# Linear attention and a mixture of experts on one core: where a constant is added, and how an inner layer is rectified and split

## The edit

The constant of the quotient's denominator is added by ScalarE (`denominator`), and VectorE's step loop takes `statistics` after the two reductions. In ScalarE's step loop the casts of the expert weights stand behind the step's two copies. In the third stage ScalarE adds the bias and rectifies from PSUM in four activations of 256 columns to a float32 tile `hid`; VectorE casts that to the high half and subtracts to get the low half. Row numbers of every block have a place of their own, and VectorE no longer waits for an earlier scatter. The rings of loaded blocks and of result blocks have 6 places in place of 4. `down` makes its bias product first, in one matmul, then the products of the high half, then those of the low half.

```diff
...
     W_CHUNK = 2
-    XG = 4
+    XG = 6
     Y_LOADS = 8
...
         table_f = sb("table_f", [P, 3, NBLK])
-        yid = sb("yid", [P, XG, GPB], I32)
+        yid = sb("yid", [P, NBLK, GPB], I32)
...
             nc.gpsimd.memset(neg1[:], -1.0).then_inc(const_done, 1)
+            nc.gpsimd.memset(den_eps[:], DEN_EPS).then_inc(const_done, 1)
             nc.gpsimd.memset(ones_b[:], 1.0).then_inc(const_done, 1)
...
                     nc.gpsimd.indirect_dma_start(out=y_rows, in_=ysb[:, n % XG, g], in_offset=None,
-                                                 out_offset=bass.IndirectOffsetOnAxis(ap=yid[:, n % XG, g:g + 1], axis=0)
+                                                 out_offset=bass.IndirectOffsetOnAxis(ap=yid[:, n, g:g + 1], axis=0)
                                                  ).then_inc(y_scattered[n % XG], 16)
...
                 nc.scalar.activation(wf2[:, ec], wf2[:, ec], ACT.Copy, scale=sc[:, 13:14]).then_inc(wcast_done, 1)
+
+            def denominator(u):
+
+                par = u % 2
+                act.wait_ge(red_done, (u + 1) * TPU)
+                if u >= 2:
+                    act.wait_ge(y_done, u - 1)
+                nc.scalar.activation(rd[:, par], nd[:, par].rearrange("p a (j h) -> p a j h", j=NPL)[:, :, DH, :], ACT.Identity,
+                                     bias=den_eps[:, :]).then_inc(den_done, 1)
...
-            act.wait_ge(scale_done, 1)
-            nc.scalar.activation(b1s[:], b1T[:], ACT.Copy, scale=sc[:, 17:18]).then_inc(b1s_done, 1)
             for s in range(U):
...
                     copy_x2T(ended_by[s - 3])
-                if s < E // W_CHUNK:
-                    for e in range(s * W_CHUNK, (s + 1) * W_CHUNK):
-                        cast_weights(e)
+                denominator(s)
                 if s - 3 in ended_by:
...
                 copy_x2(s)
+                if s == 0:
+                    act.wait_ge(scale_done, 1)
+                    nc.scalar.activation(b1s[:], b1T[:], ACT.Copy, scale=sc[:, 17:18]).then_inc(b1s_done, 1)
+                if s < E // W_CHUNK:
+                    for e in range(s * W_CHUNK, (s + 1) * W_CHUNK):
+                        cast_weights(e)
                 if s - 2 in ended_by:
...
+            act.wait_ge(b1s_done, 1)
             act.wait_ge(gap_done, 1)
...
-            def hidden_high(n):
-                act.wait_ge(pre_done, n + 1)
+            PER = 13
+            regs = [act.alloc_register(name=f"act_expert{j}") for j in range(PER)]
+
+            def hidden(n):
+
+                if n % PER == 0:
+                    act.load(regs, table_i[0:1, 1, n:n + PER])
+                act.wait_ge(up_done, n + 1)
                 if n >= 2:
-                    act.wait_ge(down_done, n - 1)
-                nc.scalar.activation(hh[:, n % 2], pre[:, n % 2], ACT.Relu).then_inc(hi_done, 1)
+                    act.wait_ge(lo_done, n - 1)
+                e = act.snap(regs[n % PER], min_val=0, max_val=E - 1)
+                for c in range(HC):
+                    at = c % 2 * SLOTS
+                    ins = nc.scalar.activation(hid[:, n % 2, c], ps[:, 2 + 2 * (n % 2) + c // 2, at:at + SLOTS], ACT.Relu,
+                                               bias=b1s[:, bass.ds(e * HC + c, 1)])
+                ins.then_inc(hid_done, 1)
...
             copy_turned(1)
-            hidden_high(0)
+            hidden(0)
             copy_turned(2)
...
                 if n + 1 < NBLK:
-                    hidden_high(n + 1)
+                    hidden(n + 1)
                 copy_y(n)
...
                 ndp = nd[:, par].rearrange("p a (j h) -> p a j h", j=NPL)
-                link(nc.vector.tensor_scalar(rd[:, par], ndp[:, :, DH, :], DEN_EPS, None, ALU.add))
+                dve.wait_ge(den_done, s + 1)
                 link(nc.vector.reciprocal(rd[:, par], rd[:, par]))
...
                     multiply(s, a)
+                reduce(s, 0)
+                reduce(s, 1)
                 if s >= 1:
                     statistics(s - 1)
-                reduce(s, 0)
-                reduce(s, 1)
                 quotient(s)
...
-            PER = 13
-            regs = [dve.alloc_register(name=f"dve_expert{j}") for j in range(PER)]
-
-
-            def hidden_pre(n):
-
-                if n % PER == 0:
-                    dve.load(regs, table_i[0:1, 1, n:n + PER])
-                dve.wait_ge(up_done, n + 1)
+            def hidden_high(n):
+                dve.wait_ge(hid_done, n + 1)
                 if n >= 2:
-                    dve.wait_ge(lo_done, n - 1)
-                e = dve.snap(regs[n % PER], min_val=0, max_val=E - 1)
-                bank = 2 + 2 * (n % 2)
-                nc.vector.tensor_tensor(pre[:, n % 2], ps[:, bank:bank + 2, :].rearrange("p b (c n) -> p (b c) n", n=SLOTS),
-                                        b1s[:, bass.ds(e * HC, HC)].unsqueeze(2).broadcast_to([P, HC, SLOTS]),
-                                        ALU.add).then_inc(pre_done, 1)
+                    dve.wait_ge(down_done, n - 1)
+                nc.vector.tensor_copy(hh[:, n % 2], hid[:, n % 2]).then_inc(hi_done, 1)
...
                 dve.wait_ge(hi_done, n + 1)
-                if n >= 2:
-                    dve.wait_ge(down_done, n - 1)
-                nc.vector.scalar_tensor_tensor(out=hl[:, n % 2], in0=pre[:, n % 2], scalar=0.0, in1=hh[:, n % 2],
-                                               op0=ALU.max, op1=ALU.subtract).then_inc(lo_done, 1)
+                nc.vector.tensor_tensor(hl[:, n % 2], hid[:, n % 2], hh[:, n % 2], ALU.subtract).then_inc(lo_done, 1)
...
                 dve.wait_ge(loaded[n % XG], 16 * (n // XG + 1))
-                if n >= XG:
-                    dve.wait_ge(y_scattered[n % XG], 16 * GPB * ((n - XG) // XG + 1))
                 link(nc.vector.scalar_tensor_tensor(out=ytok[:, n % 2, :], in0=xg[:, n % XG, :, D + 1], scalar=table_f[:, 0, n:n + 1],
                                                     in1=xg[:, n % XG, :, D], op0=ALU.not_equal, op1=ALU.add))
-                nc.vector.tensor_tensor(yid[:, n % XG, :], ytok[:, n % 2, :], aside[:, n, :], ALU.max).then_inc(yid_done, 1)
-
-
-            dve.wait_ge(b1s_done, 1)
+                nc.vector.tensor_tensor(yid[:, n, :], ytok[:, n % 2, :], aside[:, n, :], ALU.max).then_inc(yid_done, 1)
+
+
             y_rows_of(0)
             y_rows_of(1)
-            hidden_pre(0)
             for n in range(NBLK):
-                if n + 1 < NBLK:
-                    hidden_pre(n + 1)
+                hidden_high(n)
                 hidden_low(n)
...
                 if n >= 2:
-                    pe.wait_ge(pre_done, n - 1)
+                    pe.wait_ge(hid_done, n - 1)
                 xh, xl = xgT[:, n % 2, 0], xgT[:, n % 2, 1]
...
                     pe.wait_ge(y_out, n - 1)
+                both = ps[:, 6 + n % 2, 0:GPB * D].rearrange("p (g d) -> p g d", g=GPB)
+                nc.tensor.matmul(both, ones3[:, :], b2p[:, bass.ds(e, 1), :].broadcast_to([3, GPB, D]), start=True, stop=False)
+                outs = [ps[:, 6 + n % 2, g * D:(g + 1) * D] for g in range(GPB)]
+                high = [(w2[:, bass.ds(e, 1), c, 0].rearrange("p a d -> p (a d)")) for c in range(HC)]
+                low = [(w2[:, bass.ds(e, 1), c, 1].rearrange("p a d -> p (a d)")) for c in range(HC)]
+                pe.wait_ge(hi_done, n + 1)
+                for g, o in enumerate(outs):
+                    for c in range(HC):
+                        h = hh[:, n % 2, c, g * P:(g + 1) * P]
+                        nc.tensor.matmul(o, h, high[c], start=False, stop=False)
+                        nc.tensor.matmul(o, h, low[c], start=False, stop=False)
                 pe.wait_ge(lo_done, n + 1)
-                outs = [ps[:, 6 + n % 2, g * D:(g + 1) * D] for g in range(GPB)]
-                for c in range(HC):
-                    wh, wl = (w2[:, bass.ds(e, 1), c, w].rearrange("p a d -> p (a d)") for w in range(2))
-                    for g, o in enumerate(outs):
-                        slots_g = slice(g * P, (g + 1) * P)
-                        nc.tensor.matmul(o, hh[:, n % 2, c, slots_g], wh, start=(c == 0 and g == 0), stop=False)
-                        nc.tensor.matmul(o, hh[:, n % 2, c, slots_g], wl, start=False, stop=False)
-                        nc.tensor.matmul(o, hl[:, n % 2, c, slots_g], wh, start=False, stop=False)
                 for g, o in enumerate(outs):
-                    ins = nc.tensor.matmul(o, ones3[:, :], b2p[:, bass.ds(e, 1), :].rearrange("p a d -> p (a d)"),
-                                           start=False, stop=(g == GPB - 1))
+                    for c in range(HC):
+                        ins = nc.tensor.matmul(o, hl[:, n % 2, c, g * P:(g + 1) * P], high[c], start=False,
+                                               stop=(g == GPB - 1 and c == HC - 1))
                 ins.then_inc(down_done, 1)
...
```

(14 more changed lines are left out.)

## The program it belongs to

```python
x = x + attn(layernorm(x))      # x: 16 sequences x 256 tokens x 128
x = x + moe(layernorm(x))

# attn: 16 heads of 8, q and k through elu + 1, running sums over the tokens of a sequence
kv = kv + kt[..., :, None] * vt[..., None, :]
ksum = ksum + kt
y = einsum('bhi,bhij->bhj', qt, kv) / (einsum('bhi,bhi->bh', qt, ksum)[..., None] + 1e-6)

# moe: 8 experts, the best two of each token
h = relu(einsum('bsd,edh->ebsh', z, W1) + b1)       # 128 -> 512
expert_out = einsum('ebsh,ehd->ebsd', h, W2) + b2   # 512 -> 128
out = einsum('bse,ebsd->bsd', routed, expert_out)   # routed: softmax of the router, two kept, rescaled
```

## Baseline

| | before |
|---|---|
| time, median of 3 runs | 440.23 us (438.25 to 440.63) |
| time of the profiled execution, its span | 439.78 us, 438.0 us |
| TensorE (PE) busy | 312.8 us (71%) |
| VectorE (DVE) busy | 324.4 us (74%) |
| ScalarE (ACT) busy | 170.0 us (39%) |
| GpSimd (POOL) busy | 261.8 us (60%) |
| 60 to 210 us (attention): PE, DVE, ACT, POOL busy | 125.0, 132.2, 47.3, 113.9 us of 150 |
| 270 to 410 us (experts): PE, DVE, ACT, POOL busy | 125.8, 104.9, 71.7, 77.0 us of 140 |
| 330 to 360 us alone: PE busy | 28.1 us of 30 |
| ACT, copy of a turned block (128x512 from PSUM), x39 | 597 ns each |
| ACT, rectify to float16 (128x1024), x39 | 1049 ns each |

### One profiled run, no edit

One profiled execution on the slowest core, in us unless ns is written; L12 is line 12 of the kernel. 1 busy time (PEld: TensorE's weight loads), 2 busy tenths in 40 slices (PEclk: granted clock), 3 DMA queues, 4 the chain that ended last, 5 costly groups with the idle time before them and its releaser, 6 DMA issues.

```text
span 438.0 us, 8095 instructions
## 1 busy us (share of the span) xinstructions
PE 312.8 (71%) x2488; PEld 243.6 (56%) x2488; DVE 324.4 (74%) x698; ACT 170.0 (39%) x346; POOL 261.8 (60%) x247
## 2 busy tenths in 40 slices
PE   0499894987888879879642205979989987989400
PEld 0388663654665656657332104868778876878400
DVE  4488967999778988999972633876777865878357
ACT  0488408650410411421304003545446553556153
POOL 1635816999537887887757750455556553656700
PEclk9999996996998998999855556999999998999955
DMA  7970000000000100000111112222222222221188
GB/s 207 319 204 2 2 0 1 0 2 0 0 0 8 36 32 17 33 26 25 43 42 38 55 43 73 63 75 75 74 75 75 77 71 69 72 69 53 43 323 257
DMA packets 24045, 29.38 MB, mean 67 GB/s; under 512 B 3803, under 2 KB 18659, under 8 KB 24006
## 3 DMA queue, kind: packets, MB, share of 16 engines
q1 hardware_dynamic: 18566, 18.99, 14.9%
q0 software_dynamic: 4544, 9.38, 6.5%
q10 hardware_dynamic: 896, 0.50, 0.5%
HBM read 16.19 MB, written 12.67 MB: 66 GB/s over the span
## 4 chain that ended last, share of the span: by engine, by line
PE 27%; DVE 22%; issue 19%; POOL 18%; DMA 7%; ACT 6%; SPq 1%; POOLq 0%; ACTq 0%; DVEq 0%
POOL y_rows L491 14%; PE ps L1066 8%; DVE nd L794 5%; PE ps L1065 4%; POOL x_rows L450 3%; DVE work L788 2%; DMA y_rows<-wraw,yid 2%; DMA qk<-y_rows 2%; ACT xs L572 2%; PE ps L1039 2%; DVE wm L721 2%; PE ps L1087 2%; PE ps L1123 1%; DVE y_s L805 1%; DVE rd L801 1%
## 5 line engine op out<-in xcount | busy, mean ns | idle before, releaser
L491 POOL DMA_INDIRECT y_rows<-wraw,yid x78 | 81.4, 1044 | 74.4 <-ACT wraw L633 61.0
L1066 PE MATMUL ps<-kvt,tri 128*128 128x384 f32 (+1 forms) x192 | 73.2, 495 | 13.8 <-DVE work L788 12.0
L420 POOL TENSOR_TENSOR kvt<-qk,v 128x1024 f32<-128x1024 f32 x32 | 67.4, 2129 | 20.3 <-DVEq L883 7.8
L450 POOL DMA_INDIRECT x_rows<-rows,pos_i x64 | 62.6, 978 | 27.7 <-issue 17.3
L966 DVE TENSOR_TENSOR wraw<-ps,b1s 128x1024 f32<-128x1024 f32 x39 | 47.8, 1224 | 22.5 <-PE ps L1216 19.6
L1230 PE MATMUL ps<-w,wraw 128*128 x312 | 55.9, 222 | 8.4 <-DVE wraw L974 8.3
L1066 PEld LDWEIGHTS ps<-kvt,tri 128*128 128x128 f32 x192 | 38.4, 207 | 35.6 <-issue 20.4
L1231 PE MATMUL ps<-w,wraw 128*128 x312 | 55.4, 222 | 0.0
L1232 PE MATMUL ps<-w,wraw 128*128 x312 | 55.4, 221 | 0.0
L1214 PE MATMUL ps<-wraw,w1h 128*128 128x256 f16 x156 | 43.3, 277 | 7.7 <-ACT wraw L621 5.8
L788 DVE TENSOR_TENSOR work<-ps,qk 128x1152 f32<-128x1152 f32 x32 | 42.4, 1352 | 7.9 <-PE ps L1070 7.6
(11 more groups left out here) (198 smaller groups left out, 648.2 us busy)
## 6 DMA issues: line engine op xcount, KB each, us to landing
wraw<-x_rows SPq DMA_DIRECT2D x39, 130.0 KB, 2.1
qk<-y_rows SPq DMA_DIRECT2D x8, 512.0 KB, 6.8
x<-in_L_attn_x_dram SPq DMA_DIRECT2D x4, 512.0 KB, 9.6
wraw<-in_L_ffn_W_dram SPq DMA_DIRECT2D x1, 2048.0 KB, 12.4
out_dram<-x SPq DMA_DIRECT2D x8, 256.0 KB, 4.5
y_rows<-wraw,yid POOLq DMA_INDIRECT x78, 2.4
x_rows<-empty SPq DMA_DIRECT2D x9, 130.0 KB, 4.5
x_rows<-rows,pos_i POOLq DMA_INDIRECT x64, 2.3
```

The source lines that it names most:

```text
L420: nc.gpsimd.tensor_tensor(kvt[:, u % RING, a].rearrange("p (j h i) -> p j h i", j=DH, i=DH), k.unsqueeze(1).broadcast_to([P, DH, H, DH]), ...
L450: nc.gpsimd.indirect_dma_start(out=x_rows, out_offset=bass.IndirectOffsetOnAxis(ap=pos_i[:, c, t:t + 1], axis=0), in_=rows[:, t, :], in_of ...
L491: nc.gpsimd.indirect_dma_start(out=y_rows, in_=ysb[:, n % XG, g], in_offset=None, out_offset=bass.IndirectOffsetOnAxis(ap=yid[:, n % XG, g ...
L1066: nc.tensor.matmul(o, tri[:, :], kv[a][:, cols], start=(a == 0), stop=True)
```

## Expected

VectorE and TensorE were taken to limit each other in attention, and TensorE to set the pace in the expert stage. 440 less 5 and 4, rounded with the smaller matmul gain, gave 431 us, range 421 to 442 us.

## Measured

Faster: a run takes 2.9% less time than it did.

The changed kernel takes 426.78 us (median of 4 executions, 426.27 to 427.56) against 440.25 us; the ratio is 0.971, 95% interval 0.968 to 0.974. The profiled execution took 426.58 us, its span is 423.8 us (438.0 before). Some executions of one and the same kernel are slower than the rest, and a ratio is taken from the others alone, so it can differ from the ratio of the medians given.

The account below looks back on a forecast made before the run.

Parts of the forecast that it names:

- 5 us gained: Attention stage: taking the constant's addition, 14.7 us over 16 steps, off VectorE gains 5 us, not all of it.
- seems to wait: Attention: the addition takes 0.18 us with GpSimd idle, 0.84 us when started within a GpSimd instruction, whose end it awaits.
- a part of the wait should move: Attention: part of the addition's wait moves to the division's last multiply, which also stretches, to 772 ns on average.
- up to about 1.5 us: Attention, steps with a group: ScalarE's normalization and copies stand before the constant and delay it by that much.
- both waits should nearly vanish: Expert stage: VectorE's 14.0 us wait for scatters and TensorE's 7.3 us wait for the low half nearly disappear.
- I count 4 us gained: Expert stage: at TensorE's dense pace 125.8 busy us take 134 of 140 us; under 2 lost to the tail.
- the high products ahead of the low half: Expert stage, TensorE: high products start before the low half is there, so the waits nearly vanish; no size of its own.
- three reasons: Expert stage, why both waits vanish: shorter VectorE chain, row numbers waiting for no scatter, high products starting before the low half.
- One matmul less a block gives about 0.05 us each, 2 us: Expert stage, TensorE: dropping one matmul per block saves about 0.05 us each, 2 us in all.
- about 2.5 us a block, still under 3.19: Expert stage: ScalarE's four activations of 384 ns, plus 597 and 384 ns, stay below TensorE's 3.19 us block pace.
- The way to a slower kernel: ScalarE activations cost 0.2 us more each, pace about 3.4 us a block, constant late: 447 us; chance of slower 0.14.
- VectorE's chain is shorter: Expert stage: VectorE's shorter chain helps both waits nearly vanish; its four instructions summed to about 2.8 us a block.

## Review

### Why the prediction was right or wrong

The forecast was 431 us; the kernel takes 426.8 us, faster by 2.9%. The direction was right, and the gain was half as large again as forecast: 5 and 4 us were counted for the two stages, and the stages gave 5.1 and 8.3 us in the traces.

The main cause of the 13.5 us is a pair of waits of VectorE that stood ahead of work others needed. In the expert stage VectorE waited 14.0 us for earlier scatters before it wrote row numbers, which made the low half late for TensorE. With that wait alone taken away (a place of its own for each block's row numbers, and rings of 6 places) the kernel took 434.05 us, where that before took 439.0 beside it, and the stage fell from 144.0 to 138.6 us. Scatters were not all of it: 2.7 of TensorE's 8.3 us of waiting for the low half fell at the block where VectorE reads 13 expert numbers into registers, and 2.3 us stayed there with the scatters' wait gone. In the attention VectorE waited 9.1 us for projected rows before its reductions. With statistics alone put after the reductions the kernel took 434.99 us, against 438.7, and the stage fell from 164.8 to 160.7 us, 4.1 of its 5.1. The rest of the expert stage's 8.3 us is the order of `down`: with the old order put back in the changed kernel the stage was 139.9 us, 4.1 more. That kernel holds the free row numbers and the rectify on ScalarE, and is 1.3 us longer in this stage than the one with the row numbers alone; 5.4 less 1.3 and 4.1 more make the 8.3 but for rounding.

Point by point:

- Attention, "5 us gained": the size is right by luck, the reason is wrong, and this step failed. The forecast credited the addition of the constant, 14.7 us of VectorE time in 16 steps. With the constant put back on VectorE in the changed kernel, the time was 428.12 us and the stage 160.6 us against 159.6. The move bought about 1 us, less than traces scatter. The forecast did not weigh the other line of that diff, the order of statistics, though the profile had its price: 9.1 us of waiting.
- Attention, the addition "seems to wait" for the end of a GpSimd instruction: right. In the trace before, 11 of the 16 additions began while an elementwise GpSimd instruction ran, and all 11 ended 36 to 49 ns after the end of such an instruction.
- Attention, "a part of the wait should move" to the division's last multiply: right in outcome, though only the smaller part of the growth is the move's. Its mean went from 762 to 1050 ns (59 to 215 us), and to 956 ns with statistics after the reductions and the casts moved, but the constant still on VectorE. The Trainium skill, "GPSIMD Engine Reference", section "Specifications", says that GpSimd's SBUF interfaces are shared with VectorE, with contention for VectorE instructions in a two-port mode or with two SBUF inputs. The trace before agrees: the addition to a float32 tile in SBUF took 181 to 2591 ns and the multiply of two SBUF tiles 620 to 1145 ns, while the multiply of PSUM by SBUF stayed within 1341 and 1359 ns.
- Attention, a delay of the constant by "up to about 1.5 us" in steps in which ScalarE normalizes a group: too small and not the only one. VectorE waited 1.9 to 2.2 us in three such steps, and 1.9 and 2.7 us in two behind the weight casts; the sum of all steps is 11.5 us, most of what the move took off.
- Experts, "both waits should nearly vanish": right. TensorE's wait ahead of `down` went from 7.3 to 0.7 us, VectorE's for scatters from 14.0 to 0.
- Experts, "I count 4 us gained": the term was too small by half; the stage gave 8.3. It took TensorE's dense pace from the busy share of 330 to 360 us, 28.1 of 30. That stretch held two late blocks (intervals of 4.04 and 4.66 us), and TensorE's waits in them, 0.61 and 1.30 us, are all of its 1.9 idle us. Counting the intervals in the same timeline would have shown 14.0 us of delay (135.2 us for 38 intervals, less 38 times 3.19).
- Experts, the high products ahead of the low half: named as one of three reasons, and never sized. With the old order in the changed kernel the time was 429.64 us, and the stage 139.9 us in place of 135.8.
- "One matmul less a block gives about 0.05 us each, 2 us": wrong, though the 431 us do not hold it (440 less 5 and 4 is 431 already). The undisturbed block takes 3.19 us before and after. The one bias product over 256 columns takes 278 ns in the trace, the two over 128 columns take 0.28 us together (9.6 us for 34 pairs).
- ScalarE "about 2.5 us a block, still under 3.19": right. The four activations take 490 ns each but overlap, 61.4 us for 39 blocks, 1.57 us a block; with the 594 ns and 385 ns of the two copies that is 2.55 us. The way to a slower kernel, in which ScalarE sets the pace at about 3.4 us a block (by its own terms, 2.5 us and four times 0.2, it is 3.3), did not come about.
- Experts, "VectorE's chain is shorter": the first of the three reasons, and it implied that the rectify on ScalarE gains by itself: not borne out. With bias and rectify on ScalarE alone the kernel took 437.59 us, ratio 0.998 with interval 0.995 to 1.002, no difference that can be told. What it is worth together with the new order of down is open.

### What to carry to other kernels

Look in an engine's program for waits that stand ahead of work that others need sooner. An engine in order turns a wait for something not yet needed into a delay of everything behind it; more places in a ring, or another order, took 5.4 and 4.1 us off a stage here without making one instruction shorter. Read an engine's pace from the interval that repeats and count what lies above it, rather than from the busy share of a stretch. An instruction moved to a less busy engine is worth its time only if it stands early enough in that engine's order: 13.0 us left VectorE and 11.5 us came back as a wait. Moving an instruction within its engine's order also changes what it meets on other engines: of 9.1 us of wait hidden by the new order of statistics, 4.2 us came back as additions that met GpSimd's products.

### What the runs showed of the hardware

The reciprocal of a float32 tile in SBUF took 352 to 354 ns in all 16 cases before, also while GpSimd ran (86.42 us, GpSimd busy from 86.31 to 87.46 us), where the addition and the two-input multiply beside it took 1109 and 1136 ns.

VectorE's cast of 128x1024 float32 to float16 took 694 ns, the subtraction of the same shape 1225 ns. The Trainium skill, "VectorE: DVE Perf Modes", section "Mode 2×_2P — use both read ports for one tensor", says that a one-source float32 instruction in SBUF can take two elements a cycle and one with two source tensors cannot. The ratio of 1.77 here points the same way, though it is short of two.

In the four kernels with that cast and with the rectify on ScalarE, GpSimd's scatter instructions took longer, 1122 to 1158 ns on average against 1034 to 1050 ns in the four without (262 to 400 us). Which of the two did it was not tried, nor what it costs; GpSimd stood 47.3 us in the same stretch waiting for results.
